# Softmax denominators as four one-column TensorE products, inverted straight out of PSUM

**Profile.** How to read it: one execution, slowest core, us unless ns; L and a number is a source line. 1 busy time by engine, 2 the same in 40 slices (tenths; PEclk the granted TensorE clock), 3 DMA queues, 4 the chain that set the end, 5 groups by cost and what they waited for, 6 DMA issues and landing times.

```text
span 2806.0 us, 44882 instructions
## 1 busy us (share of the span) xinstructions
PE 2762.4 (98%) x13896; PEld 2291.9 (82%) x13896; DVE 2456.3 (88%) x4004; ACT 1519.3 (54%) x2727; POOL 1404.1 (50%) x1403
## 2 busy tenths in 40 slices
PE   9999999999999999999999999999999999999999
PEld 8787787798888777779887777787988877778897
DVE  8899999887889999988788998998878999898887
ACT  5555555534655555553465555555346555555534
POOL 3777776460355555546035555564603555546350
PEclk9999999999999999999999999999999999999999
DMA  3200000100300000010120000001012000000101
GB/s 91 85 9 9 13 8 5 60 1 22 111 5 5 4 4 4 5 60 1 45 87 5 5 4 4 4 5 60 1 66 67 5 5 4 4 4 7 57 1 61
DMA packets 37261, 70.19 MB, mean 25 GB/s; under 512 B 11198, under 2 KB 13504, under 8 KB 35804
## 3 DMA queue, kind: packets, MB, share of 16 engines
q1 hardware_dynamic: 37084, 68.09, 7.7%
HBM read 44.17 MB, written 20.76 MB: 23 GB/s over the span
## 4 chain that ended last, share of the span: by engine, by line
PE 84%; DVE 10%; issue 2%; ACT 2%; POOL 1%; DVEq 0%; ACTq 0%; POOLq 0%
PE ps L592 16%; PE ps L591 16%; PE ps L593 16%; PE ps L447 8%; PE ps L454 7%; PE ps L435 6%; PE ps L437 6%; PE ps L436 6%; DVE vlo L1157 1%; DVE mx L1195 1%; DVE ring L1157 1%; PE ps L600 1%; PE ps L461 1%; DVE qk L1157 1%; DVE acc L1185 0%
## 5 line engine op out<-in xcount | busy, mean ns | idle before, releaser
L1006 ACT ACTIVATE ring<-ps 128x512 fp32r<-128x512 f32 x1024 | 613.3, 599 | 819.7 <-PE ps L447 808.4
L592 PE MATMUL ps<-ring,vlo 128*128 128x512 f32 x2048 | 810.3, 396 | 0.0
L591 PE MATMUL ps<-ring,vhi 128*128 128x512 f32 x2048 | 809.8, 395 | 0.0
L593 PE MATMUL ps<-ring,vhi 128*128 128x512 f32 x2048 | 808.4, 395 | 0.0
L1157 DVE TENSOR_TENSOR ring<-ps,ring 128x512 fp32r<-128x512 f32 (+1 forms) x1080 | 730.6, 676 | 47.4 <-ACT ring L1037 24.8
L1190 DVE TENSOR_REDUCE mx<-ps 128x1 f32<-128x512 f32 x896 | 596.0, 681 | 15.3 <-issue 7.9
L1007 ACT ACTIVATE ps<-ps 128x512 f32<-128x512 f32 x1024 | 607.2, 593 | 0.0
L1753 POOL TENSOR_TENSOR stage<-stage,ring 128x512 f32<-128x512 f32 x308 | 397.0, 1289 | 321.2 <-DVE ring L1157 319.9
L1185 DVE TENSOR_TENSOR acc<-ps,acc 128x512 f32<-128x512 f32 x624 | 430.2, 689 | 112.4 <-ACT ps L1007 111.1
L591 PEld LDWEIGHTS ps<-ring,vhi 128*128 128x128 f32 x2048 | 387.0, 189 | 89.9 <-issue 1.9
L593 PEld LDWEIGHTS ps<-ring,vhi 128*128 128x128 f32 x2048 | 384.3, 188 | 92.7
(11 more groups left out here) (258 smaller groups left out, 4282.6 us busy)
## 6 DMA issues: line engine op xcount, KB each, us to landing
image<-x SPq DMA_DIRECT2D x32, 512.0 KB, 4.6
out<-stage SPq DMA_DIRECT2D x64, 256.0 KB, 3.5
vhi<-d_store SPq DMA_DIRECT2D x4, 1888.0 KB, 7.2
vlo<-d_store SPq DMA_DIRECT2D x4, 1888.0 KB, 11.8
stage<-r_store SPq DMA_DIRECT2D x28, 256.0 KB, 3.9
qk<-qk SPq DMA_DIRECT2D x48, 64.0 KB, 1.9
stage<-weights SPq DMA_DIRECT2D x4, 472.0 KB, 3.5
d_store<-whi SPq DMA_DIRECT2D x1, 1888.0 KB, 6.0
```

Source lines behind the costliest of these rows:

```text
L591: pe.matmul(o, vhi_t[:, t, ch], hi, start=(t == 0), stop=False)
L592: pe.matmul(o, vlo_t[:, t, ch], hi, start=False, stop=False)
L593: last = pe.matmul(o, vhi_t[:, t, ch], lo, start=False, stop=(t == NT - 1))
L1006: act.activation(prob[:, (t + 2) % 4, 0, :], ps[:, 4 + t % 2, :], ACT.Exp)
```

**Old kernel.**

| | before |
|---|---|
| median of 3 runs | 2806.6 us (2806.5 to 2808.04) |
| the profiled execution's own time | 2807.84 us |
| its span | 2806.0 us |
| granted TensorE clock, mean | 0.999 |
| TensorE products busy | 2762.4 us (98%) |
| VectorE busy | 2456.3 us (88%) |
| ScalarE busy | 1519.3 us (54%) |
| GpSimd busy | 1404.1 us (50%) |

**Computes.**

```python
# layer 0; x is (4, 256, 64, 64), n = 4096 pixels
q = jnp.einsum('oc,bcn->bon', wq, xf) + bq[None, :, None]      # 32 channels
k = jnp.einsum('oc,bcn->bon', wk, xf) + bk[None, :, None]
v = jnp.einsum('oc,bcn->bon', wv, xf) + bv[None, :, None]      # 256 channels
scores = jnp.einsum('bdi,bdj->bij', q, k)
attn = jax.nn.softmax(scores, axis=-1)
out = jnp.einsum('bcj,bij->bci', v, attn)
return out.reshape(b, c, h, w) + x
```

**Modification.** TensorE now takes the summed probabilities as the stationary operand, every fourth column for each of four products, and one column of ones as the moving one. So column j of the answer holds, on partition p, the denominator of query 4p + j. VectorE inverts these 128x4 values directly out of PSUM at the place where it copied the row. The transfers that stored the row and read it back are gone, with the reciprocal at tile 6; the two that store the inverses and spread them stay.

```diff
-RECIP_TILE, OUT_TILES = 6, (11, 13, 15, 17)
+OUT_TILES = (11, 13, 15, 17)
...
                 k = 16 * grp(b, g) + 16
                 sp.wait_ge(m_free, m_base(b, g) + M_PER_GROUP + 2)
-                sp.dma_start(r_store[0:1, :], acc_z[0:1, :]).then_inc(row_out, 16)
-                sp.wait_ge(row_out, k)
-                sp.dma_start(rden[:, 0:QT], r_store[0, :].rearrange("(p q) -> p q", q=QT)).then_inc(row_in, 16)
-                sp.wait_ge(den_i, grp(b, g) + 1)
-                sp.dma_start(r_store[1, :].rearrange("(p q) -> p q", q=QT), rden[:, QT:2 * QT]).then_inc(inv_out, 16)
+                sp.dma_start(r_store[0, :].rearrange("(p q) -> p q", q=QT), rden[:, :]).then_inc(inv_out, 16)
                 sp.wait_ge(inv_out, k)
-                sp.dma_start(acc_z, r_store[1:2, :].to_broadcast([P, CHUNK])).then_inc(inv_in, 16)
+                sp.dma_start(acc_z, r_store[0:1, :].to_broadcast([P, CHUNK])).then_inc(inv_in, 16)
...
                 pe.wait_ge(den_s, grp(b, g) + 1)
                 pe.wait_ge(m_free, m_base(b, g) + NT + 2)
-                pe.matmul(ps[:, 6, :], f(sel[:, :]), acc_p, start=True, stop=True).then_inc(m_ready, 1)
+                for j in range(QT):
+                    last = pe.matmul(ps[:, 6, j:j + 1], acc_p[:, j:CHUNK:QT], f(sel[:, 0:1]), start=True, stop=True)
+                last.then_inc(m_ready, 1)
...
                 if step == 0:
                     dve.wait_ge(m_ready, m_base(b, g) + M_PER_GROUP)
-                    dve.tensor_copy(acc_z[0:1, :], ps[0:1, 6, :]).then_inc(m_free, 1)
-                    return
-                if step == 5:
-                    dve.wait_ge(row_in, 16 * grp(b, g) + 16)
-                    dve.reciprocal(rden[:, QT:2 * QT], rden[:, 0:QT]).then_inc(den_i, 1)
+                    dve.reciprocal(rden[:, :], ps[:, 6, 0:QT]).then_inc(m_free, 1)
                     return
...
-                    if t == RECIP_TILE:
-                        output_rows(b, g, bank, 5)
```

More of the change, by code:

```diff
@@ L135, in build @@
         acc = sb("acc", CHUNK)
-        rden = sb("rden", 2 * QT)
+        rden = sb("rden", QT)
         attn = acc[:, 0:P]
@@ L219, in build @@
         o_scaled, o_free = sem("o_scaled"), sem("o_free")
-        den_p, den_f, den_s, den_i = (
-            sem(n) for n in ("den_p", "den_f", "den_s", "den_i"))
-        row_out, row_in, inv_out, inv_in = (sem(n) for n in ("row_out", "row_in", "inv_out", "inv_in"))
+        den_p, den_f, den_s = (sem(n) for n in ("den_p", "den_f", "den_s"))
+        inv_out, inv_in = (sem(n) for n in ("inv_out", "inv_in"))
         grp = lambda b, g: b * (NCH - 1) + g
@@ L1976 @@
     args.append(nc.dram_tensor("d_store", (2, P, ND), F32, kind="Internal").ap())
-    args.append(nc.dram_tensor("r_store", (2, CHUNK), F32, kind="Internal").ap())
+    args.append(nc.dram_tensor("r_store", (1, CHUNK), F32, kind="Internal").ap())
     args.append(nc.dram_tensor("out", (B * CT, P, N), F32, kind="ExternalOutput").ap())
```

**Effect.** Change in run time: +0.84%.

The kernel became slower: 2830.47 us (median; 2829.63 to 2831.49 in four runs) against 2806.84 us in the same rounds. The ratio is 1.0084, with an interval of 1.0068 to 1.01, so +23.6 us. The profiled execution took 2830.53 us, its span 2828.7 us, 22.7 us more than before. The forecast was 2807 us, with 8 chances in 10 between 2799 and 2820, so the time lies outside.

What follows compares the result with a forecast made beforehand. TensorE was taken to bound the kernel: 0.88 us of new loads against 0.86 us removed gave +0.02 us a group, +0.6 us in 28 groups, all else nothing. Forecast 2807 us, 8 in 10 between 2799 and 2820 us.

Steps and rivals of the forecast that it cites:

- That TensorE alone sets the time at this place: In a whole attention group TensorE waits for no VectorE, ScalarE or transfer, only 0.2 us holes of its own issue.
- That the old product costs 0.86 us a group: The removed fp32 product of 512 columns, two records, holds TensorE 0.86 us in each of 28 groups.
- That each new product has two records, so that eight loads stand there with nothing to hide behind: The four added one-column fp32 denominator products, if each has two records, make eight unhidden weight loads on TensorE.
- That these eight loads follow each other every 0.11 us and take 0.88 us: Denominator loads on TensorE, spaced as in rows with 128-column moving operands: 0.88 us, +0.02 us a group.
- The prediction's slower alternative: Denominator loads strided or unable to overlap: 0.19 us each, eight 1.5 us, +18 us, 2825 us; slower by over 0.2%: 0.25.
- The prediction's faster alternative: One-column denominator products' loads at half spacing: eight take 0.44 us, 12 us back, 2795 us; faster by over 0.2%: 0.17.
- That a shorter way through VectorE and the transfers gives nothing: VectorE's 0.67 us saved a group becomes waiting for ScalarE; with two small transfers fewer, nothing, at most 2 us.

**Why the prediction was wrong.**

The main cause of the loss is how the stationary operand is read. Every fourth fp32 column, 16 bytes apart, makes a weight load last 329 ns, and loads start 0.234 us apart. So the denominators hold TensorE for 1.74 us instead of 0.86 in each of 28 groups. With the same four products on neighbouring columns a load lasts 192 ns and loads start 0.112 us apart, and the kernel took 2808.85 us, 1.0009 of before (0.9999 to 1.0019); with every fourth column it took 2830.47 us, 1.0084 of before (1.0068 to 1.01).

**That TensorE alone sets the time at this place: right.** It was read from a busy tenth of 9 in every slice and from a group in which TensorE waited for no other engine. The span grew by 22.7 us and TensorE's busy time by the same 22.7 us, and the idle times that grew, on ScalarE and behind it on VectorE, go back to TensorE's next score product.

**That the old product costs 0.86 us a group: right.** With it put back alone, and the rest of the change kept, the kernel took 2807.64 us beside 2807.15 for before, and in both traces each of the 28 old products holds TensorE for 0.85 to 0.88 us.

**That each new product has two records, so that eight loads stand there with nothing to hide behind: right.** The trace has 224 loads in 28 groups, and seven of their distances make 1.64 of the 1.74 us that the four products hold TensorE.

**That these eight loads follow each other every 0.11 us and take 0.88 us: this step failed.** The 0.11 us came from loads of 128 neighbouring columns, and the prediction's sum took over their spacing though the new operand takes only every fourth element. Measured were 0.234 us of spacing and 1.74 us in all, 0.88 us more than before in each of 28 groups, 24.6 us by the timeline, 23.6 between the medians. For neighbouring columns the term was right: the same four products on those have 0.112 us of spacing and take 0.90 us in all.

**The prediction's slower alternative named the cause and priced it too low.** It put the stride of four elements and a load that can't overlap the product before it into one branch, at the full 0.19 us of a load, 1.5 us in a group and 2825 us. But 0.19 us is the duration of a load of neighbouring columns; the strided load lasts 0.33 us and the next starts 0.234 us behind it. A slower kernel got a chance of 0.25, and the range ended at 2820 us, below this branch. The prediction's faster alternative, loads at half the spacing and 2795 us, is out: not even those of neighbouring columns started less than 0.11 us apart.

**That a shorter way through VectorE and the transfers gives nothing: right.** By the rows of the copy and the two reciprocals VectorE has 18.3 us less to do, and its busy time, in which overlapping records count once, fell by 12.0 us. Two transfers in each group went away, and the one that spreads the inverses sets out 3.4 us behind the first denominator product instead of 14.4. With the old product put back and all this kept, the kernel stayed at the time of before: VectorE's next sum of tiles was waiting for ScalarE anyway and then waited 1.11 us instead of 0.61, and its multiplications by the inverses stood idle for nothing either before or after.

The Trainium skill, SBUF — State Buffer, section Specifications (TRN2), asks for at least two accesses to each line of 16 bytes for full bandwidth; fp32 elements 16 bytes apart have one. The traces agree, with a spacing of 0.234 us at 16 bytes, 0.118 at 8 (with every second column the kernel took 2811.39 us, 1.0016 of before) and 0.112 at 4.

What stays open: whether the loads are slow for lines of 16 bytes or for something else that begins between a distance of 8 and 16 bytes; 12 bytes wasn't tried. Nor was it tried whether a strided moving operand pays the same. The median at 8 bytes, 2811.39 us, is some 2 us above what its trace explains, at the edge of its interval.

**What to carry to other kernels.**

A product with a short moving operand was priced here by its weight loads, and a weight load by how its operand lies in memory: before borrowing a spacing from other rows, compare the distance between elements, not only the shape. If an answer is wanted in another order, take the stationary columns from neighbouring places and look for a later write, or an idle engine, that can bear the reordering; no run here did that part, as with neighbouring columns the inverses went to other queries. And on an engine that is busy all the time, turning one long product into several short ones needs its own sum of loads; on neighbouring columns this one came out even (0.90 against 0.86 us, 2808.85 against 2807.15 us), so nothing was to be won here even at the best.

**What the runs showed of the hardware.**

- The fp32 load of a 128x128 stationary operand took 0.192 us with neighbouring elements, 0.196 us at 8 bytes distance and 0.329 us at 16 bytes; back to back the loads started 0.112, 0.118 and 0.234 us apart.
- A one-column fp32 product on neighbouring columns costs as much as its two loads: four products took 0.90 us, eight loads 0.112 us apart are 0.90 us, and the single moving column added nothing that shows. One fp32 product of 512 columns took 0.86 us.
- VectorE's reciprocal of 128x4 values took 0.170 us out of SBUF and, out of PSUM, 0.183 us in the changed kernel and 0.173 us in each of the three that edit its product; the copy of one row of 512 took 0.67 us.
